# One joined matrix for the messages of the last graph layer, with the degree term added on VectorE

**Profiler page.** The page is one execution under the profiler, slowest core; times in us unless marked ns, Lnnn a source line. Parts: engine busy times, 40 slices in busy tenths (PEclk is TensorE's granted clock), DMA queues, the critical chain, the costliest instruction groups (busy, mean ns, idle before and its releaser), DMA issues.

```text
span 2648.0 us, 58999 instructions
## 1 busy us (share of the span) xinstructions
PE 2353.2 (89%) x20705; PEld 2075.0 (78%) x20705; DVE 1588.0 (60%) x2721; ACT 1271.9 (48%) x3044; POOL 109.5 (4%) x88
## 2 busy tenths in 40 slices
PE   1479999999999999999987799999998625999897
PEld 1369999999999999999975577777787614888644
DVE  8668777777777777777755555555575483000033
ACT  1246666666666666666611466666786410000133
POOL 3100000000000000000000000000000240000000
PEclk6589999999999999999965899999999857999899
DMA  5401111111111111111143422222384146888321
GB/s 166 123 33 73 73 68 54 73 73 73 49 73 73 73 58 63 73 73 69 52 114 92 173 106 105 105 105 105 138 315 164 48 117 255 300 302 299 98 62 56
DMA packets 183684, 299.35 MB, mean 113 GB/s; under 512 B 13256, under 2 KB 136523, under 8 KB 183523
## 3 DMA queue, kind: packets, MB, share of 16 engines
q1 hardware_dynamic: 179488, 284.33, 30.9%
q0 software_dynamic: 4144, 14.34, 1.9%
HBM read 198.15 MB, written 100.49 MB: 113 GB/s over the span
## 4 chain that ended last, share of the span: by engine, by line
PE 80%; DVE 9%; issue 3%; DVEq 3%; DMA 3%; ACT 1%; POOLq 0%; SPq 0%; POOL 0%; ACTq 0%; PEldq 0%
PE ps L703 21%; PE ps L762 18%; PE ps L692 15%; PE ps L686 8%; PE ps L746 7%; PE ps L801 4%; PE ps L895 2%; PE ps L732 2%; DVE hT_s L1272 1%; DVE carry L1469 1%; DVE big L1198 1%; DMA hs<-node_rows 1%; PE ps L620 1%; PE ps L792 1%; DMA big<-edge_counts 1%
## 5 line engine op out<-in xcount | busy, mean ns | idle before, releaser
L703 PE MATMUL ps<-big,rows_area 128*128 128x128 f32 x4802 | 659.6, 278 | 0.0
L703 PEld LDWEIGHTS ps<-big,rows_area 128*128 128x128 f32 x4802 | 587.6, 191 | 0.1
L1001 ACT CAST edge_area<-ps 128x392 f16<-128x392 f32 x784 | 380.9, 486 | 410.8 <-PE ps L686 410.8
L762 PE MATMUL ps<-big,rows_area 128*128 128x256 f16 (+1 forms) x4900 | 543.6, 272 | 25.9 <-DMA big<-edge_counts 25.9
L692 PE MATMUL ps<-edge_area 128*128 128x196 f16 x4704 | 540.7, 249 | 0.0
L762 PEld LDWEIGHTS ps<-big,rows_area 128*128 128x128 f16 x4900 | 469.6, 98 | 79.4 <-DMA big<-edge_counts 26.1
L692 PEld LDWEIGHTS ps<-edge_area 128*128 128x128 f16 x4704 | 421.4, 97 | 0.3
L1007 ACT COPY big<-ps 128x392 f32<-128x392 f32 x784 | 381.7, 487 | 29.8 <-PE ps L692 1.3
L686 PE MATMUL ps<-edge_area 128*128 128x196 f16 x2352 | 335.1, 250 | 15.2 <-DVEq L1421 15.2
L1416 DVE TENSOR_TENSOR edge_area<-lo_pair,carry 128x768 f16<-128x768 f16 x392 | 218.7, 558 | 211.5 <-PE ps L692 166.3
L1417 DVE TENSOR_TENSOR edge_area<-cell_pair,carry 128x1176 f16<-128x1176 f16 x392 | 299.6, 764 | 0.0
(11 more groups left out here) (210 smaller groups left out, 1650.5 us busy)
## 6 DMA issues: line engine op xcount, KB each, us to landing
big<-edge_counts SPq DMA_DIRECT2D x336, 448.0 KB, 4.9
edge_counts<-edge_area SPq DMA_DIRECT2D x49, 1568.0 KB, 5.7
hs<-node_rows POOLq DMA_DIRECT2D x21, 448.0 KB, 4.5
edge_area<-in_x SPq DMA_DIRECT2D x14, 448.0 KB
x_stream<-edge_area SPq DMA_DIRECT2D x14, 448.0 KB, 4.0
node_rows<-edge_area SPq DMA_DIRECT2D x14, 448.0 KB
edge_area<-x_stream SPq DMA_DIRECT2D x14, 448.0 KB, 3.9
node_rows<-rows_area SPq DMA_DIRECT2D x7, 448.0 KB
```

The costliest lines, as they stand in the source:

```text
L703: last = mm(p_sum[par], h0[:, n, :], w32[:, par, n, :], start=(n == 0), stop=(n == NB - 1))
L762: last = mm(p_block[par][:, 0:width, :], planes[:, p, sh, :], piece[:, par, k, 0:width, j, :], start=(sh == 0 and p == 0), stop=(sh == NB ...
L1001: nc.scalar.copy(store_slot[:, par, :, cols], p_count[s % 2]).then_inc(sem("count_taken"), 1)
```

**Old kernel.**

| what | value |
|---|---|
| time, median of 3 runs | 2649.56 us (2644.44 to 2656.32) |
| profiled execution, its own time | 2649.81 us |
| its span in the profile | 2648.0 us |
| busy: TensorE, VectorE, ScalarE | 2353.2, 1588.0, 1271.9 us |
| mean granted clock of TensorE | 0.920 |
| last aggregation, first to last matmul | 2217.36 to 2482.6 us |
| one turn of the last loop, L1641 to L1641 | 2530.93 to 2550.77: 19.84 us |
| in a turn: transposes, copy, W_in product | 0.93, 0.91, 1.77 us |
| in a turn: W_hh and W_ih of gate r, other gates | 1.77, 1.50, 6.03 us |
| in a turn: output product L801 | 1.83 us |

**Task.**

```python
def _L3_gnn_ref(x, edge_index, W_in, b_in, W_msg, W_ih, b_ih, W_hh, b_hh, W_out, b_out):
    src, dst = (edge_index[0], edge_index[1])
    h = x @ W_in.T + b_in
    m = h @ W_msg
    agg = jax.ops.segment_sum(m[src], dst, num_segments=n_nodes)
    gi = agg @ W_ih.T + b_ih
    gh = h @ W_hh.T + b_hh
    i_r, i_z, i_n = jnp.split(gi, 3, axis=-1)
    h_r, h_z, h_n = jnp.split(gh, 3, axis=-1)
    r = jax.nn.sigmoid(i_r + h_r)
    z = jax.nn.sigmoid(i_z + h_z)
    n = jnp.tanh(i_n + r * h_n)
    h_new = (1.0 - z) * n + z * h
    return h_new @ W_out.T + b_out
...
h = jnp.maximum(_layernorm(x, axis=-1), 0.0)
x = x + _L3_gnn_ref(h, edge_index, ...)
```

**Modification.** W_in and W_msg are multiplied into one 128 x 128 matrix `msg_of_sum`, and W_msg and `b_in` into one column `msg_of_one`, on TensorE ahead of the last aggregation; ScalarE copies them out of PSUM. In the loop the summed messages are one product of `msg_of_sum` with `agg`. The degree row is loaded spread over all 128 partitions, into the region `carry`, before the pieces of the last aggregation; VectorE multiplies it by `msg_of_one` and adds the product. The products with W_in and `b_in_row` on the sum, the product `messages` and two ScalarE copies are gone. The counters that only break up waits are all given the one name `passed`.

```diff
-        deg_row = rows_area.view(0, NPAD)
+        deg_all = carry.view(0, NPAD)
...
+            sp.wait_ge(sem("area_free3"), 1)
+            sp.dma_start(deg_all, deg_dram[:, 0:NPAD].to_broadcast([P, NPAD])).then_inc(sem("deg_row_in"), 16)
             branch(sp, order, edges_any(3), load_pieces(3))
...
-            sp.wait_ge(sem("agg_done3"), 1)
-            sp.dma_start(deg_row[0:1, :], deg_dram[:, 0:NPAD]).then_inc(sem("deg_row_in"), 16)
...
+            mm(pD[:, 0:D], wt["WinT"][:], ident[:], start=True, stop=True).then_inc(sem("win_flipped"), 1)
...
+            pe.wait_ge(sem("win_rows"), 1)
+            mm(pD[:, TILE:TILE + D], win_rows, wt["Wmsg"][:], start=True, stop=True)
+            mm(pD[:, TILE + D:TILE + D + 1], wt["Wmsg"][:], b_in[:], start=True, stop=True).then_inc(sem("weights_joined"), 1)
             pe.wait_ge(sem("x_new"), 2 * NS)
...
                 pe.wait_ge(sem("n_in"), i + 1)
-                wide(pC, [(wt["WinT"][:], step_view(agg, i)),
-                          (bias["b_in_row"][:], step_view(deg_row, i, slice(0, 1)))]).then_inc(sem("hid_sum"), 1)
-
-            def messages(i):
-
-                pe.wait_ge(sem("hid_sum_s"), i + 1)
-                wide(pD, [(wt["Wmsg"][:], fixed_view(ah_s))]).then_inc(sem("msg_sum"), 1)
+                wide(pC, [(msg_of_sum[:], step_view(agg, i))]).then_inc(sem("msg_sum"), 1)
...
             pe.wait_ge(sem("agg_done3"), 1)
-            pe.wait_ge(sem("deg_row_in"), 16)
+            pe.wait_ge(sem("sum_weights"), 2)
...
                 gates(i)
                 hidden(i + 1)
                 output(i)
-                messages(i + 1)
...
-                act.wait_ge(sem("hid_sum"), i + 1)
-                nc.scalar.copy(ah_s, pC[:, 0:W]).then_inc(sem("hid_sum_s"), 1)
-                act.wait_ge(sem("msg_sum"), i + 1)
-                nc.scalar.copy(am_s, pD[:, 0:W]).then_inc(sem("msg_sum_s"), 1)
...
+            def take_messages(i):
+                dve.wait_ge(sem("msg_sum"), i + 1)
+                V.scalar_tensor_tensor(out=am_s, in0=steps_of(deg_all, i), scalar=msg_of_one[:, 0:1], in1=pC[:, 0:W],
+                                       op0=ALU.mult, op1=ALU.add).then_inc(sem("msg_sum_s"), 1)
+
+            dve.wait_ge(sem("deg_row_in"), 16)
+            dve.wait_ge(sem("sum_weights"), 2)
+            take_messages(0)
+
+            def gru(i, more):
                 dve.wait_ge(sem("n_gate"), i + 1)
                 dve.wait_ge(sem("r_ready"), i + 2)
                 V.scalar_tensor_tensor(out=t_s, in0=pD[:, 0:W], scalar=b_hn, in1=r_s, op0=ALU.add, op1=ALU.mult)
                 dve.drain()
                 V.tensor_tensor(t_s, t_s, pC[:, 0:W], ALU.add).then_inc(sem("n_in"), 1)
+                if more:
+                    take_messages(i + 1)
                 dve.wait_ge(sem("tanh"), i + 1)
                 V.tensor_tensor(r_s, steps_of(hid2, i % 2), n_s, ALU.subtract)
...
+            with dve.Fori(0, NS - 1) as i:
+                gru(i, True)
+            gru(NS - 1, False)
```

More of the change, by code:

```diff
@@ L168, in build_gnn @@
         flipped = take(4 * W // 2, F16).rearrange("p (s c n) -> p s c n", s=2, c=2)
-        am_s, ah_s, t_s, newT_s = (edge_area.view(n * W, W) for n in range(4))
+        am_s, t_s, newT_s = (edge_area.view(n * W, W) for n in range(3))
+        win_rows = edge_area.view(EDGE_WORDS - D, D)
         xs2 = edge_area.view(4 * W, 2 * W)
@@ L225, in build_gnn @@
         chunk_idx = sb("chunk_idx", [P, NGT], I32)
+        msg_of_sum = sb("msg_of_sum", [P, D])
+        msg_of_one = sb("msg_of_one", [P, 1])
         w_max = sb("w_max", [P, 1])
@@ L338, in step @@
                     sp.wait_ge(sem("x_seen"), i + 1 + s * NS)
-                    sp.sem_inc(sem("sp_passed"), 1)
+                    sp.sem_inc(sem("passed"), 1)
                     sp.wait_ge(sem("rows_out"), i * 16 + 16 + s * NS * 16)
                     if new_x:
-                        sp.sem_inc(sem("sp_passed"), 1)
+                        sp.sem_inc(sem("passed"), 1)
                         sp.wait_ge(sem("x_out"), i * 16 + 16 + (s - 1) * NS * 16)
@@ L542, in f @@
                         pool.wait_ge(sem("g_mm"), j * (2 * NT) + mm_base(l) + 2 * NT)
-                        pool.sem_inc(sem("g_slots_taken"), 1)
+                        pool.sem_inc(sem("passed"), 1)
                         nc.gpsimd.tensor_copy(chunk_slot[:], index[:, bass.ds(j * 2, 2)])
@@ L553, in idle @@
             def idle():
-                pool.sem_inc(sem("idle"), 1)
+                pool.sem_inc(sem("passed"), 1)
             def load_rows(name, used):
@@ L560, in load_rows @@
                     pool.wait_ge(sem(used), i + 1)
-                    pool.sem_inc(sem("rows_used"), 1)
+                    pool.sem_inc(sem("passed"), 1)
                     pool.dma_start(hs[:], rows_of(rows_dram, i + 1)).then_inc(sem(name), 16)
@@ L579, in normalise @@
                 pool.wait_ge(sem("x_new"), i + NS)
-                pool.sem_inc(sem("norm_begun"), 1)
+                pool.sem_inc(sem("passed"), 1)
                 nc.gpsimd.tensor_tensor(norm, f_all[:, bass.ds(i * SB, SB), :], over_rows(gain), ALU.mult)
@@ L699, in weigh @@
                     pe.wait_ge(sem("weight_taken"), h * SGS + SGS + 4)
-                    pe.sem_inc(sem("pe_passed"), 1)
+                    pe.sem_inc(sem("passed"), 1)
                     pe.wait_ge(sem("sum_taken"), h + 1)
@@ L896, in wide, with step_view @@
                 return last
-            def step_view(v, i, rows=slice(0, P)):
-                return lambda lo, n: v[rows, bass.ds(i * W + lo, n)]
+            def step_view(v, i):
+                return lambda lo, n: v[:, bass.ds(i * W + lo, n)]
             def fixed_view(v):
@@ L951, in _ @@
             hidden(0)
-            messages(0)
             with pe.Fori(0, NS - 1) as i:
@@ L997, in take_supergroup @@
                     act.wait_ge(sem(f"half_saved{par}"), i * 16 + 16)
-                    act.sem_inc(sem("act_passed"), 1)
+                    act.sem_inc(sem("passed"), 1)
                 act.wait_ge(sem("count_ready"), h * SGS + s + 1)
@@ L1035, in idle @@
             def idle():
-                act.sem_inc(sem("idle"), 1)
+                act.sem_inc(sem("passed"), 1)
             def count_pieces():
@@ L1115, in _ @@
             nc.scalar.activation(gain[:], gain[:], ACT.Sqrt).then_inc(sem("std_ready"), 1)
+            act.wait_ge(sem("win_flipped"), 1)
+            nc.scalar.copy(win_rows, pD[:, 0:D]).then_inc(sem("win_rows"), 1)
             def stage_cliques(i):
@@ L1134, in _ @@
             ln_std(2, NS - 1)
+            act.wait_ge(sem("weights_joined"), 1)
+            nc.scalar.copy(msg_of_sum[:], pD[:, TILE:TILE + D]).then_inc(sem("sum_weights"), 1)
+            nc.scalar.copy(msg_of_one[:], pD[:, TILE + D:TILE + D + 1]).then_inc(sem("sum_weights"), 1)
             act.wait_ge(sem("agg_done3"), 1)
@@ L1488, in take_block @@
                         dve.wait_ge(sem(f"deg_in{par}"), i * 16 + 16)
-                        dve.sem_inc(sem("dve_passed"), 1)
+                        dve.sem_inc(sem("passed"), 1)
                     n = width * SUBD
@@ L1637, in _ @@
             b_hn = b_gates["b_hh"][:, 2:3]
-            with dve.Fori(0, NS) as i:
+            def take_messages(i):
[6 more added lines that the diff above has]
+            def gru(i, more):
                 dve.wait_ge(sem("n_gate"), i + 1)
```

**After the run.** The edit cost 0.78% of the run time.

The changed kernel takes 2672.82 us (median of 4 runs, 2668.83 to 2674.46), the kernel before 2651.3 us in the same comparison (median of 4 runs). The ratio is 1.0078, with a 95% interval of 1.0057 to 1.0098: slower by 21.5 us, 0.8%. The profiled execution took 2673.82 us, its span is 2672.0 us, and the mean granted clock 0.915 (0.920 before).

What follows compares the result with a forecast made beforehand. The prediction took the last aggregation as bound by TensorE and each loop turn as a chain of gates, VectorE, tanh, VectorE, output product. Its terms, +8 - 12 + 13 + 12 = +21 us, gave 2670 us, range 2652 to 2692.

Steps and rivals of the forecast that it cites:

- The spread row ahead of the pieces: Before the last aggregation: the 3.2 MB degree row, queued ahead of the pieces, takes 7.9 us and delays matmuls, +8 us.
- The start of the last loop: Last aggregation's end to step 0's gates: no row wait, one product for three, about 15 us, -11 to -13 us.
- The subtraction held up: Each loop turn: the new VectorE operation starts the subtraction 2.5 us later; net +2.3 us a turn, +13 us.
- The W_msg product gone from the path: Each loop turn, before the next gates: 1.5 us product leaves, but the y addition remains, so 0.3 us is won.
- The fallen clock: Loop turns: TensorE idles about 4.6 us; output product 1.5 us longer in most turns, some gates slow, +12 us.

**Why the prediction was right.**

The time was forecast at 2670 us (2652 to 2692) and slower with a chance of 0.68; 2672.82 us were measured, against 2651.3 before. The main cause is where VectorE adds the degree term. It stands between the addition that feeds the tanh and the subtraction behind the tanh, and has to wait there, 2.74 us a turn, for a product that TensorE finishes late. With that one operation moved behind the turn's last addition, the kernel took 2653.6 us (ratio to before 1.0008, 0.9997 to 1.0019), 19 us less than the changed kernel, and a turn of the last loop 20.28 us on average in place of 23.87. The two other effects nearly cancel: 8.1 us lost ahead of the last aggregation and 11.3 us won at the start of the last loop.

Point by point:

- **The spread row ahead of the pieces, forecast +8 us: right.** The first matmul of the last aggregation comes 12.70 us after VectorE's last operation before it, against 4.58. The stage behind it took as long as before (264.7 and 265.3 us), so the delay reached the end. With the load moved behind the pieces (the blocks of edge counts that this stage streams in) the first matmul came after 4.43 us and the kernel took 2662.8 us. The Trainium skill says in "DMA: Bandwidth & Descriptors", section "Queues, rings and completion order", that each DMA engine consumes the descriptors of a ring in the order of the ring. By that rule, pieces issued behind a large load start behind it; the trace agrees, with 11.83 us of waiting for pieces where 4.29 us stood before.
- **The start of the last loop, forecast -11 to -13 us: right in size, not in its parts.** From the last eviction to the end of the first step's gates it measured 28.0 and then 16.8 us. The forecast added up a start of 15 us, without the wait for the degree row and wholly at full clock. But the clock also fell without the wait: the kernel before with its row loaded early still needed 23.0 us, with W_msg at 3.35 us and a gate product at 2.96 us, both at half clock. In the changed kernel too the stretch of 4.8 us after the first copy ran at 0.67, which cost some 1.5 us by an estimate from the 3.29 us that the same products take in a turn.
- **The subtraction held up, forecast 2.5 us a turn: right.** The output product starts 9.7 us after the gates' end, against 7.2 us. With two more W_in products a turn, whose result nobody reads, put on TensorE in that gap, the order is as it was and the clock stays at 1.00, and a turn took 22.35 us, 2.5 us more than the 19.84 us of an undisturbed turn before.
- **The W_msg product gone from the path, forecast to win 0.3 us a turn: it won nothing.** From the output product's end to the next gates 1.52 us passed before and 1.51 us after. The forecast took the time between the end of the y addition (the output rows added to x, 1.09 us on VectorE) and the gates as slack. It is 0.28 us in both kernels (2541.08 to 2541.36 before, 2528.20 to 2528.48 after), so the gates came no sooner behind that addition than they had. The order of VectorE thus cost the full 2.5 us a turn, 15 us in six turns, where the forecast wrote 2.3 us a turn and 13 us (six times 2.3 is 13.8).
- **The fallen clock, forecast 12 us: mis-sized.** The output product took 1.54 us more in all six turns, 9.2 us, and in this profile the low clock never reached the gates, for which the forecast added the rest of its 12 us. The forecast also counted from a turn of 19.84 us at full clock, but two of the six turns of before were slow in the same way, about 3 us. So the loop grew by 21.3 us (some 15 and 9 us, less 3) where 13 + 12 = 25 were forecast.

The parts that belong to the change sum to +8.1 - 0.6 - 11.3 + 21.3 - 0.2 = +17.3 us, and the medians differ by 21.5 us, with an interval of 15 to 26 us that holds both. By the parts the forecast of +21 was some 4 us high, so that it met the median this closely is partly chance. The two profiles differ by 24 us since the changed one was also 6.6 us later ahead of all this, 5.3 us of it lost to the clock in 42 matmuls 1340 us into the kernel, in a stage with the same instructions (12.76 us, against 7.47 before). Those matmuls took 7.47 us in three kernels derived from the changed one and 12.87 us in one derived from the kernel before, so the difference isn't the change's.

As to the clock: in each turn TensorE had nothing to do for 4.7 us, and the output product behind ran at a granted clock of 0.51, 1.2 GHz. The Trainium skill says in "TensorE: Matmul & The Clock Gate", section "What's actually happening", that "the default state is throttled, and activity releases the throttle". The trace agrees. With two unread products in the gap, 3.0 us of work in 4.65 us, the clock stayed at 1.00, the output product took 1.84 us in all six turns, and the kernel took 2661.8 us although it did more. So filling the idle time keeps the clock up here. That a fall needs such a gap isn't so: the kernel before had two slow output products in six turns, each with under 0.1 us of idle time directly ahead.

**What to carry to other kernels.**

Before an operation is put into an engine's order, look up when its input is ready. An engine works in the order written, so an operation that waits for a late input holds up everything behind it: here a subtraction started 2.72 us after its last input, the tanh, was there, 1.66 us of it waiting and the rest the degree term, where it had started 0.2 us after it before. Put it where its input has long been made and the next reader is still busy, here beside the output product. A product taken off another engine's chain wins nothing if that engine then waits for something else it had covered (here the y addition). And a load that is needed some 280 us later should not stand ahead of the one that a stage starts on.

**What the runs showed of the hardware that was not expected.**

- A long idle time was not needed for the clock to fall. Ahead of the output product TensorE idled for 4.7 us in the changed kernel and was slow in six turns of six. With 2.2 us of idle time (the degree term added at the turn's end) it was slow in two of six. In the kernel before it was slow in two of six as well, with under 0.1 us of idle time directly ahead of it and 1.0 us some 5 us earlier in the turn. With the gap filled, 1.7 us of idle time were left in it and none of six turns was slow. With the row loaded behind the pieces, and the gap as in the changed kernel, the slow stretch reached into the gates of the next step in two turns (first product of gate r 3.35 and 3.30 us, not 1.77), and a turn took 24.5 us on average. All of these are counts of one profiled execution each.
- The same 42 matmuls, of an earlier layer, took 7.47 us in four of the six profiles and 12.76 and 12.87 us in the other two, and each of the two versions of the last layer has followed on both. From 1350 to 1470 us both kernels ran that stage at 0.50, so the low clock only came one step sooner. A difference of 5 us between two profiles of a kernel of 2650 us can come from one fall of the clock, in a stage that nobody touched.
